# Attention in a graph network: mask bias in 32x32 tiles, weighed values evacuated by ScalarE, and another order of the prelude

**Profiler page.** The page is one execution under the profiler, slowest core; times in us unless marked ns, Lnnn a source line. Parts: engine busy times, 40 slices in busy tenths (PEclk is TensorE's granted clock), DMA queues, the critical chain, the costliest instruction groups (busy, mean ns, idle before and its releaser), DMA issues.

```text
span 278.8 us, 5890 instructions; the slowest of 8 cores (274.8 to 278.8 us)
## 1 busy us (share of the span) xinstructions
PE 226.4 (81%) x2292; PEld 143.1 (51%) x2292; DVE 210.7 (76%) x600; ACT 131.6 (47%) x285; POOL 85.5 (31%) x87
## 2 busy tenths in 40 slices
PE   4789988899987777887985787989899959995790
PEld 1445444544444555676653443556566734871670
DVE  1799999989998668889999644556664453899993
ACT  3067565557656468898773400333344322341330
POOL 3203344223968111122129800000000041762731
PEclk9599999999999799999998975699999975997996
DMA  6950000000000000000000000000000000000011
GB/s 128 311 155 4 0 0 2 1 0 2 1 0 0 2 0 1 4 1 0 2 1 0 0 2 0 2 5 2 2 5 2 2 2 2 0 0 38 6 63 48
DMA packets 2332, 5.56 MB, mean 20 GB/s; under 512 B 256, under 2 KB 512, under 8 KB 2176
## 3 DMA queue, kind: packets, MB, share of 16 engines
q1 hardware_dynamic: 2304, 5.19, 6.5%
HBM read 4.14 MB, written 1.05 MB: 19 GB/s over the span
## 4 chain that ended last, share of the span: by engine, by line
DVE 40%; PE 32%; issue 12%; ACT 7%; POOL 4%; DMA 3%; DVEq 1%; POOLq 0%; SPq 0%
DVE ffn_xo L1573 3%; DVE norm_z L155 3%; DVE attn_top L1261 3%; DVE gru_split L483 3%; DMA wt_gru_pack<-in_gru_pack 3%; PE bankA L1136 3%; DVE gru_rn L526 2%; DVE gru_state L556 2%; ACT att_probs L755 2%; DVE gru_kept L551 2%; PE bankB L1126 2%; DVE h L155 2%; PE bankH L1230 2%; PE bankG L1219 2%; DVE gru_split L481 2%
## 5 line engine op out<-in xcount | busy, mean ns | idle before, releaser
L144 POOL TENSOR_TENSOR norm_rstd<-norm_vareps,minus_half 128x4 f32<-128x4 f32 x16 | 16.7, 1046 | 54.7 <-DVE norm_vareps L130 54.7
L144 POOL TENSOR_TENSOR ffn_norm_rstd<-ffn_norm_vareps,minus_half 128x4 f32<-128x4 f32 x4 | 4.3, 1078 | 72.5 <-DVE ffn_norm_vareps L130 72.5
L1261 DVE TENSOR_REDUCE attn_top<-bankA 128x4 f32<-128x512 f32 x16 | 11.0, 690 | 20.2 <-PE bankB L1136 18.1
L120 DVE BATCH_NORM_STATS2 norm_stats<-x_sb 128x6 f32<-128x128 f32 x64 | 13.9, 279 | 4.9 <-DMA x_sb<-in_x 4.6
L1241 ACT ACTIVATE attn_probs<-bankC 128x512 f32<-128x512 f32 x11 | 6.5, 595 | 22.0 <-PE bankD L1136 22.0
L573 POOL TENSOR_TENSOR gru_zh<-gru_z,gru_state 128x512 f32<-128x512 f32 x8 | 10.2, 1270 | 21.1 <-ACT gru_z L454 21.1
L1136 PE MATMUL bankB<-k,q 32*128 32x128 f16 x192 | 15.2, 231 | 0.0
L1136 PE MATMUL bankA<-k,q 32*128 32x128 f16 x192 | 15.2, 231 | 0.0
L155 DVE TENSOR_SCALAR norm_z<-x_sb,norm_mv,norm_rstd 128x128 f32<-128x128 f32 x48 | 14.4, 363 | 0.4 <-POOL norm_rstd L144 0.3
L1136 PEld LDWEIGHTS bankA<-k,q 32*128 32x128 f16 x192 | 12.4, 97 | 2.0 <-issue 2.0
L1573 DVE SCALAR_TENSOR_TENSOR ffn_xo<-ffn_centred,ffn_rstd,ffn_lifted 128x128 f32<-128x128 f32 x16 | 11.5, 775 | 1.2 <-DVE ffn_centred L1560 1.2
(11 more groups left out here) (345 smaller groups left out, 746.3 us busy)
## 6 DMA issues: line engine op xcount, KB each, us to landing
pack<-in_pack SPq DMA_DIRECT2D x1, 1030.5 KB, 11.2
x_sb<-in_x SPq DMA_DIRECT2D x4, 256.0 KB, 10.0
adj<-in_adj SPq DMA_DIRECT2D x4, 256.0 KB, 10.6
out<-ffn_xo SPq DMA_DIRECT2D x3, 256.0 KB, 2.3
wt_gru_pack<-in_gru_pack SPq DMA_DIRECT2D x1, 579.0 KB, 7.4
row_pack<-in_row_pack SPq DMA_DIRECT2D x1, 384.0 KB, 12.8
out<-ffn_xo SPq DMA_DIRECT2D x2, 128.0 KB, 1.9
```

The costliest lines, as they stand in the source:

```text
L120: nc.vector.bn_stats(norm.stats[i % 2][:, g, :], x[:, graph(g)])
L144: nc.gpsimd.tensor_tensor(norm.rstd[s][:], norm.vareps[s][:], w["minus_half"][:], ALU.pow).then_inc(norm.rstd_ready, 1)
L1261: nc.vector.reduce_max(top[m][:, pair, 4 * half:4 * half + 4], by_graph(s1_b[u % 2][:]), AX.X).then_inc(top_ready, 1)
```

**Old kernel.**

| what | before |
|---|---|
| time, median of 3 executions | 279.97 us (279.0 to 281.07) |
| the profiled execution, its own time | 280.55 us |
| its span on the slowest core (all cores 274.8 to 278.8) | 278.8 us |
| PE busy | 226.4 us, 81% |
| VectorE busy | 210.7 us, 76% |
| ScalarE busy | 131.6 us, 47% |
| GpSimd busy | 85.5 us, 31% |
| stretch 155 to 172.6 us: PE, VectorE, ScalarE busy; granted clock | 13.00, 8.97, 2.72 us; 0.78 |
| stretch 172.6 to 211 us: the same | 35.31, 24.16, 11.94 us; 0.92 |
| stretch 211 to 231 us: the same | 16.19, 9.62, 7.40 us; 0.88 |

**Computes.**

```python
allowed = (adj > 0) | (jnp.swapaxes(adj, 1, 2) > 0) | eye
q, k, v = jnp.split(x @ Wqkv.T + bqkv, 3, axis=-1)       # heads: 8 x 16
scores = jnp.einsum('bhqd,bhkd->bhqk', q * scale, k)
scores = jnp.where(allowed[:, None], scores, -jnp.inf)
ctx = jnp.einsum('bhqk,bhkd->bhqd', softmax(scores), v)
x = _layernorm(x + ctx @ Wo.T + bo, ln1_g, ln1_b)
x = _layernorm(x + relu(x @ W1.T + b1) @ W2.T + b2, ln2_g, ln2_b)
```

**Patch.**

- The mask bias of a unit was one 128x128 matmul over 512 columns. It becomes four matmuls of 32 rows and 32 columns, each over 512 columns, on the row group of the unit's pair of heads. For that the barred links are also kept in three copies turned by 32, 64 and 96 partitions, written by DMA, six transfers a set.
- In a step all the waits of the query and key sides now come ahead of all mask matmuls.
- The copy of the weighed values out of banks F and G goes from VectorE to ScalarE.
- The q masks (one copy of q for even, one for odd heads) of sets 1 to 3 go from VectorE to ScalarE; those of set 0 stay on VectorE, behind the second layer's last slots. q16 has four buffers instead of two.
- Query units 6 and 7 use banks C and D; the maxima are turned in a bank of the key side instead of bank B, and the shift of a set is made earlier in VectorE's order.
- Query units are asked for in another order ahead of the loop, and GpSimd's residual waits for the first shift.

```diff
...
     v_mm, mask_mm = sem("v_mm"), sem("mask_mm")
     hi_ready, low_ready = [sem("q_hi_ready"), sem("k_hi_ready")], [sem("q_low_ready"), sem("k_low_ready")]
-    heads_ready = sem("heads_ready")
+    first_heads, later_heads = sem("first_heads"), sem("later_heads")
...
     def parts_of(p):
-        return q16[p % 2], k[p]
+        return q16[p], k[p]
...
         def slot(p, meanwhile=None):
             for i in range(2):
-                if i == 0:
-                    after(act, heads_ready, 2 * (p - 1))
                 act.wait_ge(qk_mm[i], p + 1)
                 nc.scalar.activation(parts_of(p)[i][:, 0, :], (q_b, zk_b)[i][p % 2][:], ACT.Identity,
...
+        def heads(p):
+            if p == 1:
+                act.wait_ge(wt.marks_ready, 5)
+            act.wait_ge(low_ready[0], p + 1)
+            for par in range(2):
+                nc.scalar.activation(q[p][par][:], q16[p][:], ACT.Copy,
+                                     scale=w["head_mark"][:, par:par + 1]).then_inc(later_heads, 1)
+        parts = Parts()
+        parts.take_h, parts.slot, parts.heads = take_h, slot, heads
         return parts
     def vector(dve):
                 nc.vector.scalar_tensor_tensor(out=part[:, 1, :], in0=(q_b, zk_b)[i][p % 2][:],
                                                scalar=w["bqk"][:, i:i + 1], in1=part[:, 0, :],
                                                op0=ALU.add, op1=ALU.subtract).then_inc(low_ready[i], 1)
-            if p == 0:
-                dve.wait_ge(wt.marks_ready, 5)
-            dve.wait_ge(low_ready[0], p + 1)
+        def heads():
+            dve.wait_ge(wt.marks_ready, 5)
+            dve.wait_ge(low_ready[0], 1)
             for par in range(2):
-                nc.vector.tensor_scalar(q[p][par][:], q16[p % 2][:], w["head_mark"][:, par:par + 1], None,
-                                        ALU.mult).then_inc(heads_ready, 1)
-        parts = Parts()
-        parts.lows = lows
+                nc.vector.tensor_scalar(q[0][par][:], q16[0][:], w["head_mark"][:, par:par + 1], None,
+                                        ALU.mult).then_inc(first_heads, 1)
+        parts = Parts()
+        parts.lows, parts.heads = lows, heads
         return parts
     parts = Parts()
     parts.gpsimd, parts.tensor, parts.scalar, parts.vector = gpsimd, tensor, scalar, vector
     parts.low_ready, parts.v_ready, parts.barred_ready, parts.h_ready = low_ready, v_ready, barred_ready, h_ready
-    parts.ones_set, parts.heads_ready = ones_set, heads_ready
...
     top = [sb(f"top{m}", [P, PAIRS, BLOCKS_OF_PAIR]) for m in range(SETS)]
     shift = [sb(f"shift{m}", [P, P], F16) for m in range(SETS)]
     rounded = sb("rounded", [P, P], F16)
+    turned = [barred] + [sb(f"turned{r}", [P, GRAPHS, P], BF16) for r in range(1, TILES)]
+    turned_in = mk.per_set("turned_in")
     spread = sb("spread", [P, PAIRS, 4, BLOCKS_OF_PAIR])
     RING = 3
     probs = [sb(f"probs{i}", [P, HALF * P]) for i in range(RING)]
     shift_hi, shift_ready = sem("shift_hi"), sem("shift_ready")
     spread_ready = sem("spread_ready")
+    def query_bank(n):
+        return s2_b[n % 2] if n in (6, 7) else s1_b[n % 2]
+    def top_bank(m):
+        return s2_b[m * UNITS % RING] if m else s2_b[2]
     def at(n):
         m, u = n // UNITS, n % UNITS
     s2_mm, probs_ready, pv_mm = sem("s2_mm"), sem("probs_ready"), sem("pv_mm")
     oT_ready, o_turned, inv_done, ctx_ready = (sem(n) for n in ("oT_ready", "o_turned", "inv_done", "ctx_ready"))
+    def sync(sp, proj):
+        def turn(m):
+            sp.wait_ge(proj.barred_ready, m + 1)
+            for r in range(1, TILES):
+                for dst, src in ((slice(0, P - Q * r), slice(Q * r, P)), (slice(P - Q * r, P), slice(0, Q * r))):
+                    sp.dma_start(graphs_of(turned[r], m)[dst], graphs_of(barred, m)[src]).then_inc(turned_in[m], 16)
+        parts = Parts()
+        parts.turn = turn
+        return parts
     def tensor(pe, proj):
-        def bar(bank, n):
-            m, half, _ = at(n)
-            nc.tensor.matmul(bank[:].rearrange("p (g r n) -> p g r n", g=2, r=2), w["minus_ident"][:],
-                             graphs_of(barred, m)[:, 2 * half:2 * half + 2].unsqueeze(2).broadcast_to([P, 2, 2, P]),
-                             start=True, stop=False)
+        def bars(sides):
+            for c in range(TILES):
+                for bank, n in sides:
+                    m, half, pair = at(n)
+                    rows = slice(Q * pair, Q * (pair + 1))
+                    links = graphs_of(turned[(c - pair) % TILES], m)[rows, 2 * half:2 * half + 2]
+                    nc.tensor.matmul(bank[Q * c:Q * (c + 1)].rearrange("p (g r n) -> p g r n", g=2, r=2),
+                                     w["minus_ident"][rows, rows], links.unsqueeze(2).broadcast_to([Q, 2, 2, P]),
+                                     start=True, stop=False)
...
         def all_scores(asked, keyed):
-            sides = [(s1_b[n % 2], n, True) for n in asked] + [(s2_b[n % RING], n, False) for n in keyed]
+            sides = [(query_bank(n), n, True) for n in asked] + [(s2_b[n % RING], n, False) for n in keyed]
             for j in range(4):
                 for term in range(len(HI_LO)):
                     for bank, n, by_query in sides:
         def await_query(n):
             m, u = n // UNITS, n % UNITS
             if u == 0:
-                pe.wait_ge(proj.heads_ready, 2 * (m + 1))
+                pe.wait_ge(proj.later_heads if m else proj.first_heads, 2 * m if m else 2)
                 pe.wait_ge(proj.low_ready[1], m + 1)
-                pe.wait_ge(proj.barred_ready, m + 1)
+                pe.wait_ge(turned_in[m], 16 * 2 * (TILES - 1))
             if n < 2:
                 pe.wait_ge(att.x_pos_ready, 2 * SETS - STREAMS + n + 1)
-            elif u == 1:
-                pe.wait_ge(shift_ready, m)
+            elif n in (6, 7):
+                pe.wait_ge(proj.low_ready[1], SETS)
             else:
-                pe.wait_ge(top_ready, n - 1)
-        def bar_queries(first):
-            if first % UNITS == 0 and 0 < first <= ALL:
-                turn_top(first // UNITS - 1)
-            if first < ALL:
-                for n in (first, first + 1):
-                    await_query(n)
-                    bar(s1_b[n % 2], n)
-                return (first, first + 1)
-            return ()
-        def queries(first, end):
-            for n in range(first, end, 2):
-                all_scores(bar_queries(n), ())
+                pe.wait_ge(top_ready, n - 3 if n in (8, 9) else n - 1)
+        def queries(first):
+            asked = (first, first + 1)
+            for n in asked:
+                await_query(n)
+            bars([(query_bank(n), n) for n in asked])
+            all_scores(asked, ())
         def turn_top(m):
             pe.wait_ge(spread_ready, m + 1)
-            nc.tensor.transpose(s1_b[1][:, 0:P], spread[:].rearrange("p a c j -> p (a c j)"),
+            if m == 0:
+                pe.wait_ge(proj.low_ready[0], SETS)
+            else:
+                pe.wait_ge(probs_ready, m * UNITS - RING + 1)
+            nc.tensor.transpose(top_bank(m)[:, 0:P], spread[:].rearrange("p a c j -> p (a c j)"),
                                 w["ident"][:]).then_inc(top_mm, 1)
         def await_key(n):
             m, u = n // UNITS, n % UNITS
-            if u == 0:
-                pe.wait_ge(shift_ready, m + 1)
             if n == 0:
                 pe.wait_ge(wt.select_ready, 1)
-                for i in range(2):
-                    pe.wait_ge(proj.low_ready[i], SETS)
+            if n < 2:
+                pe.wait_ge(top_ready, UNITS - 1 + n)
+            elif u == 0 or n == 2:
+                pe.wait_ge(shift_ready, m + 1)
             after(pe, probs_ready, n - RING + 1)
         def scores(first, ahead):
-            for n in (first, first + 1):
+            asked, keyed = (ahead, ahead + 1) if ahead < ALL else (), (first, first + 1)
+            for n in asked:
+                await_query(n)
+            for n in keyed:
                 await_key(n)
-                bar(s2_b[n % RING], n)
-            asked = bar_queries(ahead)
+            bars([(query_bank(n), n) for n in asked] + [(s2_b[n % RING], n) for n in keyed])
+            if first == 0:
+                pe.wait_ge(shift_ready, 1)
             shifts(first)
-            all_scores(asked, (first, first + 1))
+            all_scores(asked, keyed)
+            if (first + 2) % UNITS == 0 and first + 2 < ALL:
+                turn_top((first + 2) // UNITS)
         def weigh(n):
             (m, half, pair), go = at(n), n // 4
...
     def scalar(act):
             after(act, pv_mm, n - RING + 1)
             nc.scalar.activation(probs[n % RING][:], s2_b[n % RING][:], ACT.Exp).then_inc(probs_ready, 1)
-        parts = Parts()
-        parts.unit = unit
+        def evacuate(go):
+            act.wait_ge(pv_mm, 4 * go + 4)
+            after(act, o_turned, go - 1)
```

(75 more changed lines are left out.)

**After the run.** Run time went down by 4.0%.

| what | before | changed |
|---|---|---|
| time, median | 280.05 us (279.0 to 281.07, 4 runs) | 268.84 us (267.33 to 269.84, 4 runs) |
| ratio, with 95% interval | | 0.9595 (0.9537 to 0.9654) |
| the profiled execution, its own time | 280.55 us | 269.84 us |
| its span on the slowest core (all cores) | 278.8 us (274.8 to 278.8) | 268.1 us (261.7 to 268.1) |
| PE, VectorE, ScalarE, GpSimd busy | 226.4, 210.7, 131.6, 85.5 us | 216.3, 201.2, 142.0, 85.4 us |

The change is faster by 4.1%. A kernel's time is the median of all its executions; the ratios leave out two executions, one each in two of the experiments, that fell in a slower state of the chip. The next table places the gain.

What follows compares the result with a forecast made beforehand. It took a chain of waits through VectorE to bound the stretch ahead of the loop, and a ring or TensorE the loop's steps; 6 + 2 + 2.5 = 10.5 us, 9.5 kept, gave 270.5 us, 8 in 10 between 263.5 and 277.5.

Steps and rivals of the forecast that it cites:

- its three terms: Gains of 6 us ahead of the attention loop, 2 us in its TensorE-limited steps and 2.5 us at its set boundaries.
- 6 us ahead of the attention loop: On the chain of waits through VectorE: 6 us taken of 1.1 + 1.5 + 1.5 + 2.5, since new waits will appear.
- 4.5 us in the loop: In the 16 attention steps: about 2 us from steps limited by TensorE, and 2.5 us from two set boundaries.
- The 1 us that it took off its sum of 10.5: Whole kernel: of 10.5 us it kept 9.5, for what lies behind the loop is untouched.
- The q masks: Ahead of the loop: two pairs on VectorE's chain, 1.10 and 1.54 us, both move to ScalarE, which idles there.
- blocks 6 and 7 in banks of their own: Ahead of the loop: one round of masks, scores and maxima, about 2.5 us in the chain, overlaps another.
- the shift turned beside them: Ahead of the loop: the first shift, 1.5 us between block 7's maxima and the next query bias, turned in another bank.
- the two set boundaries: In the loop: both lose their extra ScalarE wait, 3.15 against 1.92 us, for 2.5 us together.
- The tiles: In the loop: 32x32 masks overlap, 0.4 us a step instead of 0.87; only TensorE-limited steps gain, about 2 us in all.
- the ring of maxima, masks and scores: In the loop: sets the 2.73 us step, keeps its 1.29 us of maxima, with all masks now behind them.
- The copy on ScalarE: In the loop: the copy taken from VectorE is off the ring elsewhere and counts nothing.

**Why the prediction was right on the time, and wrong on where it comes from.**

The forecast was 270.5 us, and 268.84 were measured. Its direction and total held, but two of its three terms were mis-sized, in opposite ways: it had 6 us ahead of the attention loop and 4.5 us in the loop; the traces show 12.8 us ahead of it (start of the first exponentials, mean of the cores) and a loop 0.5 us longer. That the total came out is luck: the errors cancelled. The 1 us that it took off its sum of 10.5 rested on no row either; that what lies behind the loop is untouched, the reason given, takes nothing off what is ahead of it.

**The main cause: the stretch ahead of the loop is shorter, for the larger part because VectorE is freed there.** The first exponentials start at 161.91 us instead of 174.73 (means of the cores). Two edits alone, q masks of three sets on ScalarE and GpSimd's residual held until the first shift, put into the kernel before, took it to 273.09 us, against 281.18 without them on the same chip, and brought the first exponentials 7.9 us forward. Undone one at a time in the changed kernel, they cost 4.8 us (the masks) and 2.8 us (the residual, whose interval overlaps that of the changed kernel, while the first exponentials came 3.3 us later). Of the 12.8 us, 7.9 are these two, 6.0 come with the new order, banks and shift, and the tiles with their waits take 1.1 back.

**The q masks: right mechanism, too small.** The prediction counted the 1.1 and 1.5 us of two pairs of masks that lie on the chain of waits. A third pair lay on it, 0.87 us at 141.04 us, and left it as well. Above all the prediction did not follow what VectorE's delay did to TensorE: in the kernel before, TensorE stood idle for 3.09 us until h was written, was busy for 2.91 of 6 us between 147 and 153 us, and its granted clock fell to 0.85 on average, so that the next eight matmuls of the values took 1.71 us where the changed kernel needs 0.89. With VectorE freed in the kernel before, TensorE was busy for 5.69 us of the same stretch, at 1.00.

**GpSimd's wait: not seen.** It is one line of the diff, which the prediction does not mention. GpSimd's residual ran beside VectorE; while it did, the last normalisations took 2.54 us instead of 1.10 and a pair of q masks 1.93 instead of 0.87. Let loose again in the changed kernel, it brought 1.54 us for the normalisations, 2.31 us for the masks and 272.05 us for the kernel. The maxima, which read PSUM, keep 0.68 us with it and without it in the changed kernel. The Trainium skill, SBUF — State Buffer, section Who interferes with whom, has the rule: VectorE and GpSimd share a pair of SBUF ports, which operations such as tensor_scalar from SBUF to SBUF can claim, while a reduction never contends on this chip. The trace agrees with both (1.10 to 2.54 us, and 0.68 us unchanged); as the maxima read PSUM as well, it can't tell which of the two spared them.

**Queries in another order, blocks 6 and 7 in banks of their own, the shift turned beside them: right in kind.** The old order put back cost 1.2 us in time, within its uncertainty, and 2.1 us in the first exponentials. The kernel with whole masks and all the rest of the change is at 0.939 of before, that with VectorE alone freed at 0.9714: the difference, 9 us, is left for order, banks and the earlier shift, since the copy's move is worth nothing that the runs can measure. Banks and shift were not run by themselves, so how the 9 us divide stays open; the moments put some 6 us of it ahead of the loop (first exponentials 160.83 against 166.87), where the prediction had 4, and 2.5 us in it (44.64 against 47.17). The prediction had 2.5 us for the two set boundaries, where the loop goes on to the next set's shift. Each costs a step of 4.24 and one of 3.01 us with VectorE alone freed, and 6.34 us for the two steps with whole masks and the rest: 1.8 us for both. The two steps around the last queries gave another 0.6 (2.96 and 3.02 us to 2.08 and 3.27).

**The tiles: the sign was wrong.** The prediction gave them 2 us. That sixteen of them overlap was right: the masks of a step start within 0.06 us. With whole masks, each behind its own wait, the kernel took 263.33 us, 5.7 us less than the change. Two things cost more than the tiles save. First, in the change all masks stand behind the last maxima, so the ring of maxima, masks and scores that sets the shortest steps is 2.82 us instead of 2.73, and TensorE is idle for 2.01 us ahead of the first step; with the tiles kept and each unit waiting for itself the ring was 2.73 us again and the kernel 3.8 us faster. Second, TensorE's clock fell: in the change it was 0.50 over the first four steps (3.8 to 4.1 us each on the slowest core), where with whole masks it stayed at 1.00. Tiles with own waits still had a first step of 3.7 us on every core and stayed 1.9 us behind whole masks. The prediction had seen that the masks now come behind the maxima, and drew no cost from it. The saving is clear only in the steps that TensorE bounds: 3.01 us with whole masks, 2.73 with tiles and own waits.

**The copy on ScalarE: right.** It counted nothing, and put back on VectorE the kernel took 269.44 us against 268.84, a ratio of 0.9594 against 0.9595.

In sum, by ratios times 280 us: VectorE freed 8.0, order, banks and shift 9 by difference, tiles and their waits back 5.7, is 11.3 us; it adds up to what was measured because the 9 is a difference. What is left open: what about the tiles lets the clock fall, the shorter work or the copies by DMA; they came and went together in every run. DMA traffic did not lower it everywhere: between 147 and 153 us of the changed kernel the queues moved 88 GB/s beside a clock of 1.00.

**What to carry to other kernels.**

Read every line of a diff for who runs beside whom: holding GpSimd's residual back was worth 2.8 us here, because it had been stretching VectorE's work on the chain. An instruction made cheaper on TensorE is no gain where TensorE waits anyway, and here the clock fell with it; collect waits only if nothing useful could be issued between them. A total that fits is no proof of its terms: test the parts, one undone at a time and the main one alone.

**What the runs showed of the hardware that was not expected.**

A 32x512 tile mask lasts as long as a whole 128x512 one, 0.38 us at full clock, and the sixteen of a step start within 0.06 us. The length of TensorE's pause hardly told whether the clock would fall. With tiles and own waits TensorE stood idle for 1.02 to 1.03 us ahead of the first step, and the clock fell; with whole masks it stood idle for 0.93 to 0.94 us at the same place, and the clock stayed at 1.00. Nor do the busy times tell the two apart: 4.62 of 6 us just ahead of the fall, and 4.44 of 6 in the stretch that kept 1.00. The Trainium skill, TensorE: Matmul & The Clock Gate, section What's actually happening, has two clocks, 1.2 and 2.4 GHz; the two levels agree with the rows, 0.50 and 1.00. VectorE's operations on a PSUM operand kept their 0.74 us beside GpSimd, while those from SBUF to SBUF grew by up to 2.7 times (q masks, 0.87 to 2.31 us).
